# Layer 2's scores in a four-layer graph network: eight strands a partition, q rows in PSUM, a ring of six

## Chip, cores and metric

One core of one Trainium2 chip. The metric is the device time of one execution of the whole program, in microseconds (us).

## The reference, cut to what matters

Four graph layers run one after the other over 6250 nodes with 128 features and 100000 edges, sorted by target `dst`; each edge has a source, a target and one of 32 types. The change lies in layer 2, which is this:

```python
q = (x @ Wq_w + Wq_b)[dst]
Wk1, Wk2, Wk3 = jnp.split(Wk_w, 3, axis=0)
k_node = x @ Wk1
k_rel = (W_r.mean(axis=-1)) @ Wk2
v_rule = rule_emb[rule_ids] @ Wk3
k_base = k_node[src] + k_rel[edge_type] + Wk_b
scores = (jnp.sum(q * k_base, axis=-1)[:, None] + q @ v_rule.T) * scale
...
proj = jnp.einsum('nd,rdo->nro', x, W_r)
msg = proj[src, edge_type] * attn_mean[:, None]
```

## The kernel before, in words

The edges, padded to 128 x 784, lie as 128 partitions of 784 columns (NC), edge p * 784 + j in partition p, column j. Earlier stages leave in device memory `table_k`, one row of 128 per node; `table_q`, one row of 164 per node (QROW: 128 of q, 32 products with the relations, 4 with the rules); and `spread_q`, one row of 164 per edge, which holds the row of the edge's target where a target's edges begin and zeros elsewhere. `order.keep` is 0 where a target begins and 1 elsewhere, so `row = row * keep + spread` walks along the columns and gives each edge its target's row without a gather.

`scores_and_projections` (L2259) does two unrelated things at a time. VectorE, POOL and SP make the scores: 49 iterations (STEPS) of a hardware loop, each of two halves `h` of U = 8 columns, with two buffers, one for each half. SP loads eight columns of `spread_q` (L2374). POOL issues eight indirect DMAs, each of which gathers one row of `table_k` for each of 128 partitions (L2365). VectorE walks the eight columns, each in two pieces of 82 that follow one another (L2302), waits for the gathered rows, multiplies them with the rows of q (L2306), picks the edge's type by comparing (L2307, L2310), copies the four rule products out (L2308), reduces (L2309, L2311), adds into `base` (L2312) and, as its last act of a half step, casts the eight indices for that half's next use (L2314). That cast raises `idx_ready[h]`, for which POOL and SP both wait. So the chain of one buffer is cast, gather, landing, product, cast.

Meanwhile TensorE and ScalarE make `proj`, all 32 projections of every node: 50 columns (NB), each of eight matmuls of 128x512 into the eight banks of PSUM (L2320). ScalarE copies a column of x into `fed` (L2344), empties the banks into halves of one buffer `proj` (L2340) and stores each half as 1024 KB on its own DMA queue (L2342); a half is written again only after its store has landed.

The stage ends with a barrier of all engines; the next one, the sum of layer 2's messages (`sum_strands`, L839), needs the scores and the projections. `sum_strands` serves layers 0, 1 and 2 (tiles l0z, l1z, l2z). It is written out without a loop: POOL gathers ahead in a ring of six turns of 16 gathers (L907), VectorE multiplies rows by factors that lie in PSUM (L940, L941) and walks four strands of a partition side by side (L881 into PSUM, L882 back), and SP stores each step of the sums, 128 x 4 pieces of 512 bytes, four such stores a turn (L916).

Two helpers set the waits: `hold` is a wait with an empty instruction behind it, and a `Chain` makes an operation wait for the one before it on the same engine.

## Time and profile before

| | us |
|---|---|
| median of 3 runs | 8002.83 |
| lowest and highest | 8002.13, 8011.8 |
| the profiled execution, its own time | 8044.48 |
| its span in the trace | 8042.6 |
| POOL busy in the span | 5394.5 (67%) |
| VectorE (DVE) busy | 3865.8 (48%) |
| ScalarE (ACT) busy | 681.2 (8%) |
| TensorE (PE) busy | 900.6 (11%) |

The page cuts the span into 40 slices of 201 us. The pass of layer 2's scores is the stretch from about 4284 to 5482 us, slices 22 to 28, the only ones in the second half in which TensorE is busy for long. A group's mean is the time of one instruction; "idle before" is what its engine waited just ahead of the group's instructions, with the releaser behind the arrow. "issue" means that the profile shows nothing that it waited for.

### The profile page before, as it was taken

What the parts mean: (1) busy time and instruction counts of PE and PEld (TensorE: products, weight loads), DVE (VectorE), ACT (ScalarE), POOL (GpSimd) and SP (SyncE); (2) the same over time, 40 slices, a digit from 0 to 9 for tenths busy, and PEclk for the clock granted to TensorE, in tenths of its full rate; (3) what the DMA queues carried; (4) which work ended last, traced back from release to release, by engine and by line L of the source; (5) the groups of instructions that cost most, each with busy time, mean ns of one, the idle gap of its engine ahead of it and who ended that gap; (6) DMA issues with size and microseconds to landing.
All of it is one profiled execution on the core that took longest, in us unless ns stands there. A gap on an engine that the chain in (4) does not pass through costs nothing. (4 is left out here: it accounts for less than half of the span.)

```text
span 8042.6 us, 25707 instructions
## 1 busy us (share of the span) xinstructions
PE 900.6 (11%) x3542; PEld 564.0 (7%) x3542; DVE 3865.8 (48%) x7789; ACT 681.2 (8%) x1577; POOL 5394.5 (67%) x5196
## 2 busy tenths in 40 slices
PE   7500000000000000000025555000000001000000
PEld 5500000000000000000012222000000001000000
DVE  8994445414444333333335666668333334336435
ACT  1021111000000010000013333000000003000002
POOL 0067777767777757777755666667777766767772
PEclk9999755555555555555567877555555555555555
DMA  2081000214333333333325666332333321323331
GB/s 50 1 309 27 2 2 2 55 22 108 98 98 96 96 87 104 94 94 94 94 65 193 241 244 234 104 103 78 103 94 94 94 79 56 83 81 122 98 87 57
DMA packets 564754, 772.37 MB, mean 96 GB/s; under 512 B 129867, under 2 KB 441217, under 8 KB 545001
## 3 DMA queue, kind: packets, MB, share of 16 engines
q0 software_dynamic: 166800, 284.15, 14.9%
q1 hardware_dynamic: 379572, 375.57, 14.7%
q10 hardware_dynamic: 18210, 111.02, 3.6%
q14 instruction: 144, 1.18, 0.0%
q8 instruction: 28, 0.46, 0.0%
HBM read 358.18 MB, written 412.16 MB: 96 GB/s over the span
## 5 line engine op out<-in xcount | busy, mean ns | idle before, releaser
L2365 POOL DMA_INDIRECT l2s_krow<-table_k,l2s_idx x784 | 775.6, 989 | 403.7 <-issue 259.7
L907 POOL DMA_INDIRECT l2z_rows<-proj,l2z_idx x784 | 849.1, 1083 | 262.3 <-issue 243.0
L907 POOL DMA_INDIRECT l1z_rows<-table,l1z_idx x784 | 826.4, 1054 | 279.8 <-issue 246.2
L907 POOL DMA_INDIRECT l0z_rows<-table,l0z_idx x784 | 833.8, 1063 | 256.9 <-issue 246.1
L756 POOL DMA_INDIRECT l3z_rows<-table,l3z_idx x784 | 800.5, 1021 | 281.2 <-issue 237.3
L1895 POOL DMA_INDIRECT first_sj<-scores,first_atdst x784 | 809.0, 1032 | 256.8 <-issue 256.8
L2302 DVE SCALAR_TENSOR_TENSOR l2s_qrow<-l2s_qrow,g_dokeep,l2s_zrow 128x82 f32<-128x82 f32 x1568 | 368.8, 299 | 188.6 <-DVE l2s_qrow L2302 128.2
L2320 PE MATMUL l2s_bank<-l2o_wr,l2s_fed 128*128 128x512 f32 x800 | 421.6, 687 | 310.7 <-ACT l2s_fed L2344 212.5
L732 DVE SCALAR_TENSOR_TENSOR l3z_acc<-l3z_acc,l3z_xx,l3z_msg 128x128 f32<-128x128 f32 x784 | 277.8, 354 | 241.7 <-DVE l3z_acc L732 135.8
L940 DVE TENSOR_TENSOR l1z_msg<-l1z_rows,l1z_factors 128x1024 f32<-128x1024 f32 (+1 forms) x50 | 60.0, 1200 | 647.9 <-DMA l1z_rows<-table,l1z_idx 647.9
L590 POOL DMA_INDIRECT spread_s<-first_rows,first_sostarti x50 | 65.3, 1307 | 447.7 <-POOLq L59 432.7
L940 DVE TENSOR_TENSOR l2z_msg<-l2z_rows,l2z_factors 128x1024 f32<-128x1024 f32 (+1 forms) x50 | 60.0, 1200 | 600.3 <-DMA l2z_rows<-proj,l2z_idx 599.9
L963 DVE TENSOR_TENSOR l0z_a<-l0z_rows,mid_sjd 128x64 f32<-128x64 f32 (+1 forms) x50 | 13.8, 277 | 594.5 <-DMA l0z_rows<-table,l0z_idx 594.5
L2340 ACT COPY l2s_proj<-l2s_bank 128x512 f32<-128x512 f32 x392 | 224.8, 588 | 447.6 <-PE l2s_bank L2320 174.7
L2306 DVE TENSOR_TENSOR l2s_prod<-l2s_krow,l2s_qrow 128x1024 f32<-128x1024 f32 x98 | 120.2, 1227 | 207.6 <-DMA l2s_krow<-table_k,l2s_idx 111.9
L2320 PEld LDWEIGHTS l2s_bank<-l2o_wr,l2s_fed 128*128 128x128 f32 x800 | 173.1, 223 | 558.9 <-issue 556.6
L243 DVE TENSOR_TENSOR prep_key<-prep_key 128x512 f32<-128x512 f32 x292 | 202.0, 692 | 5.9 <-DVE prep_key L222 0.5
L244 DVE TENSOR_TENSOR prep_key<-prep_key 128x512 f32<-128x512 f32 x292 | 201.4, 690 | 0.0
L803 DVE TENSOR_TENSOR l3z_e<-l3z_rows,l3h_sd 128x16 f32<-128x16 f32 (+1 forms) x50 | 9.0, 181 | 303.3 <-DMA l3z_rows<-table,l3z_idx 285.0
L252 DVE COPY_PREDICATED prep_pay<-sd_mask,prep_wide 128x512 f32<-128x512 int32 x77 | 69.7, 906 | 152.3 <-ACT prep_pay L301 73.6
L881 DVE TENSOR_TENSOR l2z_kept<-l2z_acc,l2z_keep 128x512 f32<-128x512 f32 x196 | 136.3, 696 | 9.8 <-issue 0.4
L881 DVE TENSOR_TENSOR l0z_kept<-l0z_acc,l0z_keep 128x512 f32<-128x512 f32 x196 | 136.3, 696 | 9.5
(566 smaller groups left out, 4222.7 us busy)
## 6 DMA issues: line engine op xcount, KB each, us to landing
proj<-l2s_proj ACTq DMA_DIRECT2D x100, 1024.0 KB
spread_q<-prep_zero SPq DMA_DIRECT2D x98, 656.0 KB
l2s_zrow<-spread_q SPq DMA_DIRECT2D x98, 656.0 KB
prefix<-l0z_acc SPq DMA_DIRECT2D x196, 256.0 KB
prefix<-l1z_acc SPq DMA_DIRECT2D x196, 256.0 KB
prefix<-l2z_acc SPq DMA_DIRECT2D x196, 256.0 KB
prefix<-l3z_acc SPq DMA_DIRECT2D x48, 1040.0 KB
first_sj<-scores,first_atdst POOLq DMA_INDIRECT x784
```

The lines of the kernel that those rows point to most:

```text
L243: v.tensor_tensor(new_lo, hi, lo, ALU.min).then_inc(self.ranked, 1)
L244: v.tensor_tensor(new_hi, hi, lo, ALU.max).then_inc(self.ranked, 1)
L732: v.scalar_tensor_tensor(acc[:, c, u, 0:D], sum_before(k, u)[:, 0:D], w.factor(k, lo, u), msg[:, u], ALU.mult, ALU.add).then_inc(summed, 1)
L756: nc.gpsimd.indirect_dma_start(out=rows[:, k % RING, u, :], out_offset=None, in_=table, in_offset=bass.IndirectOffsetOnAxis(ap=idx[:, lo + ...
L881: chain(v.tensor_tensor(kept[:], last, bc_last(keep[:, lo + u], D), ALU.mult))
L907: nc.gpsimd.indirect_dma_start(out=rows[:, k % RING, c * (hi - lo) + u, :], out_offset=None, in_=table, in_offset=bass.IndirectOffsetOnAxi ...
L1895: nc.gpsimd.indirect_dma_start(out=sj[:, j, :], out_offset=None, in_=g.scores0, in_offset=bass.IndirectOffsetOnAxis(ap=at_dst[:, j:j + 1], ...
L2302: chain.add(v.scalar_tensor_tensor(qrow[:, h, u, w], prev, order.keep[:, bass.ds(i * 16 + 8 * h + u, 1)], zrow[:, h, u, w], ALU.mult, ALU. ...
L2306: chain.add(v.tensor_tensor(prod[:], krow[:, h], qrow[:, h, :, 0:D], ALU.mult))
L2320: nc.tensor.matmul(bank[k][:], fed[:], wr[:, k * wide:(k + 1) * wide], start=True, stop=True).then_inc(multiplied, 1)
L2340: nc.scalar.copy(proj[:, k * wide:(k + 1) * wide], bank[k][:]).then_inc(copied, 1)
L2365: nc.gpsimd.indirect_dma_start(out=krow[:, h, u, :], out_offset=None, in_=g.table_k, in_offset=bass.IndirectOffsetOnAxis(ap=idx[:, h, u:u ...
```

## The change

Only `scores_and_projections` changes; all loops in it are written out.

- Each partition's 784 columns become eight strands of 98 columns (ROWS8, STEPS8). A step takes one column of each strand, so the walk has 98 steps of one multiplication by `keep` and one addition, both on 8 x 164 elements, with the rows `qrow` in PSUM and always in place. The first rows of the eight strands are gathered into `q0`.
- `krow` is a ring of six steps (KRING). All indices are cast at the start; POOL waits for the product of six steps before (`used`).
- `zrow` is a ring of three loads (ZRING), each of two steps (ZSTEPS): 128 x 8 pieces of 2 x 164 elements.
- Type products and q.k products lie in one tile `prod` and are summed by one reduction.
- TensorE reads x's columns where they lie, uses four banks in a ring, and waits only for the copy of four matmuls before. ScalarE no longer copies columns.

```diff
@@ -2256,123 +2256,107 @@
         mm.then_inc(self.turned, 1)
+ROWS8 = 8
+STEPS8 = NC // ROWS8
+KRING, ZRING, ZSTEPS = 6, 3, 2
+BANKS = 4
 def scores_and_projections(nc, name, g, order, base, qv, xT, wr):
...
+    parts, wide = 8, TYPES * D // 8
     with Space(nc, name) as s:
-        krow = s.sb("krow", [P, 2, U, D])
-        zrow = s.sb("zrow", [P, 2, U, QROW])
-        qrow = s.sb("qrow", [P, 2, U, QROW])
...
+        krow = s.sb("krow", [P, KRING, ROWS8, D])
+        zrow = s.sb("zrow", [P, ZRING, ROWS8, ZSTEPS, QROW])
+        q0, qrow = s.sb("q0", [P, ROWS8, QROW]), s.ps("qrow", [P, ROWS8, QROW])
+        pick, prod = s.sb("pick", [P, ROWS8, TYPES]), s.sb("prod", [P, ROWS8, D + TYPES])
+        idx, first = s.sb("idx", [P, NC], I32), s.sb("first", [P, ROWS8], I32)
         proj = s.sb("proj", [P, TYPES * D])
...
+        bank = [s.ps(f"bank{k}", [P, wide]) for k in range(BANKS)]
+        vs, asked, begun, summed, used = (s.sem(n) for n in ("vs", "asked", "begun", "summed", "used"))
+        multiplied, copied = s.sem("multiplied"), s.sem("copied")
         stored = [s.sem(f"stored{h}") for h in range(2)]
...
+        got = [s.sem(f"got{r}") for r in range(KRING)]
+        zgot = [s.sem(f"zgot{r}") for r in range(ZRING)]
+        def step(ap, k):
+            return ap.rearrange("p (c j) -> p c j", c=ROWS8)[:, :, k]
         with s.block() as block:
             @block.vector
             def _(eng):
                 v = nc.vector
                 chain = Chain(eng, vs)
...
-                        for u in range(U):
...
-                                chain.add(v.scalar_tensor_tensor(qrow[:, h, u, w], prev, order.keep[:, bass.ds(i * 16 + 8 * h + u, 1)],
-                                                                 zrow[:, h, u, w], ALU.mult, ALU.add))
...
-                        hold(eng, got[h], i * (16 * U) + 16 * U)
...
-                        v.tensor_tensor(base[:, c], part[:, 0], part[:, 1], ALU.add).then_inc(used[h], 1)
-                        hold(eng, used[h], i + 1)
-                        v.tensor_copy(idx[:, h], g.src[:, bass.ds(i * 16 + 16 + 8 * h, U)]).then_inc(idx_ready[h], 1)
+                v.tensor_copy(first[:], step(g.dst[:, 0:NC], 0))
+                v.tensor_copy(idx[:], g.src[:, 0:NC]).then_inc(asked, 1)
+                eng.wait_ge(begun, 16 * ROWS8)
+                chain(v.tensor_copy(qrow[:], q0[:]))
+                for k in range(STEPS8):
+                    m = k // ZSTEPS
+                    if k % ZSTEPS == 0:
+                        eng.wait_ge(zgot[m % ZRING], 16 * (m // ZRING + 1))
+                    chain.add(v.tensor_tensor(pick[:], bc_mid(g.iota[:, 0:TYPES], ROWS8), bc_last(step(g.type[:], k), TYPES), ALU.is_equal))
+                    chain(v.tensor_tensor(qrow[:], qrow[:], bc_last(step(order.keep[:], k), QROW), ALU.mult))
+                    v.tensor_tensor(qrow[:], qrow[:], zrow[:, m % ZRING, :, k % ZSTEPS], ALU.add).then_inc(summed, 1)
+                    eng.wait_ge(summed, k + 1)
+                    chain.add(v.tensor_tensor(prod[:, :, D:D + TYPES], qrow[:, :, D:D + TYPES], pick[:], ALU.mult))
+                    chain.add(v.tensor_copy(qv[:].rearrange("p a (c j) -> p c j a", c=ROWS8)[:, :, k], qrow[:, :, D + TYPES:QROW]))
+                    eng.wait_ge(got[k % KRING], 16 * ROWS8 * (k // KRING + 1))
+                    v.tensor_tensor(prod[:, :, 0:D], krow[:, k % KRING], qrow[:, :, 0:D], ALU.mult).then_inc(used, 1)
+                    chain.until()
+                    eng.wait_ge(used, k + 1)
+                    chain(v.tensor_reduce(step(base[:], k), prod[:], AX, ALU.add))
             @block.tensor
             def _(pe):
...
-                        nc.tensor.matmul(bank[k][:], fed[:], wr[:, k * wide:(k + 1) * wide], start=True, stop=True).then_inc(multiplied, 1)
...
-                    hold(pe, feed, i + 1)
...
+                for n in range(NB * parts):
+                    if n >= BANKS:
+                        pe.wait_ge(copied, n - BANKS + 1)
+                    i, k = n // parts, n % parts
+                    nc.tensor.matmul(bank[n % BANKS][:], xT[:, i, :], wr[:, k * wide:(k + 1) * wide], start=True, stop=True).then_inc(multiplied, 1)
             @block.scalar
             def _(act):
                 table = g.proj.rearrange("(p b r) f -> p (b r f)", b=NB, r=TYPES)
...
-                    nc.scalar.copy(fed[:], xcol(xT, i + 1)).then_inc(feed, 1)
+                half, part_wide = parts // 2, TYPES * D // 2
+                for n in range(NB * parts):
+                    i, k = n // parts, n % parts
+                    h = k // half
+                    if i and k % half == 0:
+                        act.wait_ge(stored[h], i * 16)
+                    act.wait_ge(multiplied, n + 1)
+                    nc.scalar.copy(proj[:, k * wide:(k + 1) * wide], bank[n % BANKS][:]).then_inc(copied, 1)
+                    if k % half == half - 1:
+                        act.wait_ge(copied, n + 1)
+                        lo = i * (TYPES * D) + h * part_wide
+                        act.dma_start(table[:, lo:lo + part_wide], proj[:, h * part_wide:(h + 1) * part_wide]).then_inc(stored[h], 16)
                 for h in range(2):
                     act.wait_ge(stored[h], 16 * NB)
...
             @block.gpsimd
             def _(pool):
...
-                        hold(pool, idx_ready[h], i + 1)
-                        for u in range(U):
...
+                pool.wait_ge(asked, 1)
+                for c in range(ROWS8):
+                    nc.gpsimd.indirect_dma_start(out=q0[:, c, :], out_offset=None, in_=g.table_q,
+                                                 in_offset=bass.IndirectOffsetOnAxis(ap=first[:, c:c + 1], axis=0)).then_inc(begun, 16)
+                for k in range(STEPS8):
+                    if k >= KRING:
+                        hold(pool, used, k - KRING + 1)
+                    for c in range(ROWS8):
+                        j = c * STEPS8 + k
+                        nc.gpsimd.indirect_dma_start(out=krow[:, k % KRING, c, :], out_offset=None, in_=g.table_k,
+                                                     in_offset=bass.IndirectOffsetOnAxis(ap=idx[:, j:j + 1], axis=0)).then_inc(got[k % KRING], 16)
             @block.sync
             def _(sp):
-                z = g.spread_q[0:EP, :].rearrange("(p j) w -> p (j w)", j=NC)
...
-                        hold(sp, idx_ready[h], i + 1)
-                        sp.dma_start(zrow[:, h].rearrange("p u w -> p (u w)"),
-                                     z[:, bass.ds(i * (2 * U * QROW) + h * U * QROW, U * QROW)]).then_inc(zgot[h], 16)
+                z = g.spread_q[0:EP, :].rearrange("(p c j) w -> p c (j w)", c=ROWS8, j=STEPS8)
+                for m in range(STEPS8 // ZSTEPS):
+                    if m >= ZRING:
+                        sp.wait_ge(summed, ZSTEPS * (m - ZRING + 1))
+                    sp.dma_start(zrow[:, m % ZRING].rearrange("p c j w -> p c (j w)"),
+                                 z[:, :, m * ZSTEPS * QROW:(m + 1) * ZSTEPS * QROW]).then_inc(zgot[m % ZRING], 16)
 def layers1_to_3(nc, g, O, a, out):
```

## Rows read from the trace of the kernel before

**Rows 1.** Timeline, first us of the pass: start, length, engine, line; idle before in brackets.
```profile
4284.40 0.15 DVE L2286 CAST l2s_first<-g_dst 128x1 int32<-128x1 f32 x1 [15.66 <-PEq L59]
...
4285.16 0.98 POOL L2359 DMA_INDIRECT l2s_qrow<-table_q,l2s_first  x1 [12.57 <-DVE l2s_part L2289]
...
4290.85 1.38 DVE L2302 SCALAR_TENSOR_TENSOR l2s_qrow<-l2s_qrow,g_dokeep,l2s_zrow 128x82 f32<-128x82 f32 x6 [5.96 <-DMA l2s_qrow<-table_q,l2s_first]
```

**Rows 2.** Timeline, end of the pass.
```profile
5464.51 0.95 POOL L2365 DMA_INDIRECT l2s_krow<-table_k,l2s_idx  x1 [0.30 <-issue]
...
5481.88 0.17 DVE L2314 CAST l2s_idx<-g_src 128x8 int32<-128x8 f32 x1
```

**Rows 3.** Windows: stretch and length; busy us (count); PE clock, DMA share, GB/s.
```profile
4284.40:5482.00 1197.60, 421.63 (x800) 173.07 (x800) 752.89 (x2356) 244.34 (x450) 776.56 (x785) 0.68 0.55 186
4287.00:5003.00 716.00, 419.59 (x799) 172.03 (x797) 440.10 (x1382) 241.70 (x445) 459.42 (x465) 0.80 0.69 241
5010.00:5464.00 454.00, 0.00 (x0) 0.00 (x0) 295.58 (x926) 1.17 (x2) 308.98 (x314) 0.50 0.36 106
```

**Rows 4.** POOL's groups, whole run: busy us, mean ns, idle before and its causes.
```profile
L907 POOL DMA_INDIRECT l1z_rows<-table,l1z_idx x784 | 826.4, 1054 | 279.8 <-issue 246.2 <-DVE l1z_idx L670 33.6
L2365 POOL DMA_INDIRECT l2s_krow<-table_k,l2s_idx x784 | 775.6, 989 | 403.7 <-issue 259.7 <-DVE l2s_idx L2314 140.2 <-DMA l0z_rows<-table,l0z_idx 2.5
```

**Rows 5.** Tile l2s_krow: count, minimum/median/maximum ns, first and last start.
```profile
L2365 POOL DMA_INDIRECT l2s_krow<-table_k,l2s_idx x784: 940/947/1992, 4286.4 to 5464.5; - x196
```

**Rows 6.** Waits of POOL in the pass: us in total, times, longest.
```profile
POOL l2s_krow L2365 <- issue: 259.7, 754, 7.2
POOL l2s_krow L2365 <- DVE l2s_idx L2314: 140.2, 28, 9.7
```

**Rows 7.** Timeline of a gather beside VectorE's product.
```profile
4823.54 1.23 DVE L2306 TENSOR_TENSOR l2s_prod<-l2s_krow,l2s_qrow 128x1024 f32<-128x1024 f32 x1 [6.04 <-issue]
...
4824.25 1.34 POOL L2365 DMA_INDIRECT l2s_krow<-table_k,l2s_idx  x1 [0.30 <-issue]
```

**Rows 8.** VectorE's groups by form, whole run: busy us, mean ns, idle before.
```profile
L2302 DVE SCALAR_TENSOR_TENSOR l2s_qrow<-l2s_qrow,g_dokeep,l2s_zrow 128x82 f32<-128x82 f32 x1568 | 368.8, 299 | 188.6 <-DVE l2s_qrow L2302 128.2 <-issue 34.0 <-DMA l2a_b<-in_L_gnn_b_dram 20.1
...
L881 DVE TENSOR_TENSOR l2z_kept<-l2z_acc,l2z_keep 128x512 f32<-128x512 f32 x196 | 136.3, 696 | 9.8 <-issue 0.4
...
L2306 DVE TENSOR_TENSOR l2s_prod<-l2s_krow,l2s_qrow 128x1024 f32<-128x1024 f32 x98 | 120.2, 1227 | 207.6 <-DMA l2s_krow<-table_k,l2s_idx 111.9 <-issue 56.5 <-DMA l2a_b<-in_L_gnn_b_dram 25.6
...
L2307 DVE TENSOR_TENSOR l2s_pick<-g_iota,g_type 128x256 f32<-128x256 f32 x98 | 41.3, 421 | 0.0
...
L867 DVE COPY l2z_keep<-g_dokeep 128x784 f32<-128x784 f32 x1 | 1.4, 1371 | 0.0
```

**Rows 9.** Timeline in layer 1's sum: gathers beside SP's stores, and beside L940.
```profile
3383.26 1.94 POOL L907 DMA_INDIRECT l1z_rows<-table,l1z_idx  x1 [0.35 <-issue]
3383.44 4.88 SPq L916 DMA_DIRECT2D prefix<-l1z_acc  x4
...
3385.50 1.79 POOL L907 DMA_INDIRECT l1z_rows<-table,l1z_idx  x1 [0.30 <-issue]
...
3387.60 1.10 POOL L907 DMA_INDIRECT l1z_rows<-table,l1z_idx  x1 [0.30 <-issue]
...
3391.80 0.95 POOL L907 DMA_INDIRECT l1z_rows<-table,l1z_idx  x1 [0.30 <-issue]
...
3516.01 1.22 DVE L940 TENSOR_TENSOR l1z_msg<-l1z_rows,l1z_factors 128x1024 f32<-128x1024 f32 x1 [10.15 <-DMA l1z_rows<-table,l1z_idx]
3516.05 0.95 POOL L907 DMA_INDIRECT l1z_rows<-table,l1z_idx  x1 [0.30 <-issue]
```

**Rows 10.** Timeline: a store of half a column, and ScalarE's wait for it.
```profile
4801.35 0.33 ACTq L2342 DMA_DIRECT2D proj<-l2s_proj  x1
...
4809.71 2.06 ACT L2340 COPY l2s_proj<-l2s_bank 128x512 f32<-128x512 f32 x4 [3.21 <-DMA proj<-l2s_proj]
```

**Rows 11.** DMA queues in the pass: packets, MB, share of 16 engines.
```profile
q10 hardware_dynamic: 14400, 104.86, 21.9%
```

More of the change, by code:

```diff
@@ L2316, in _ @@
             @block.tensor
             def _(pe):
-                def column():
-                    for k in range(banks):
-                        nc.tensor.matmul(bank[k][:], fed[:], wr[:, k * wide:(k + 1) * wide], start=True, stop=True).then_inc(multiplied, 1)
-                for i in range(STEPS):
-                    hold(pe, feed, i + 1)
-                    column()
-                pe.wait_ge(feed, NB)
-                column()
+                for n in range(NB * parts):
[3 more added lines that the diff above has]
+                    nc.tensor.matmul(bank[n % BANKS][:], xT[:, i, :], wr[:, k * wide:(k + 1) * wide], start=True, stop=True).then_inc(multiplied, 1)
@@ L2345, in _ @@
                 for h in range(2):
                     act.wait_ge(stored[h], 16 * NB)
-                    for k in range(4 * h, 4 * h + 4):
-                        act.wait_ge(multiplied, 8 * (NB - 1) + k + 1)
-                        nc.scalar.copy(proj[:, k * wide:(k + 1) * wide], bank[k][:]).then_inc(copied, 1)
-                    act.wait_ge(copied, 8 * (NB - 1) + 4 * h + 4)
-                    lo = (NB - 1) * TYPES * D + h * part_wide
-                    act.dma_start(table[:, lo:lo + part_wide], proj[:, h * part_wide:(h + 1) * part_wide]).then_inc(stored[h], 16)
@@ L2353, in _ @@
-                for h in range(2):
-                    act.wait_ge(stored[h], 16 * (NB + 1))
             @block.gpsimd
             def _(pool):
-                pool.wait_ge(fi, 1)
-                nc.gpsimd.indirect_dma_start(out=qrow[:, 1, U - 1, :], out_offset=None, in_=g.table_q,
-                                             in_offset=bass.IndirectOffsetOnAxis(ap=first[:, 0:1], axis=0)).then_inc(fg, 16)
-                for i in range(STEPS):
-                    for h in range(2):
-                        hold(pool, idx_ready[h], i + 1)
-                        for u in range(U):
-                            nc.gpsimd.indirect_dma_start(out=krow[:, h, u, :], out_offset=None, in_=g.table_k,
-                                                         in_offset=bass.IndirectOffsetOnAxis(ap=idx[:, h, u:u + 1], axis=0)).then_inc(got[h], 16)
+                pool.wait_ge(asked, 1)
```

49 lines of the change are left out of this document (removed).

## The prediction

> **What bounds the kernel now.** I first read the page's table by engine and its list of costliest groups, to see which engine works in the pass that is changed; then windows of busy time cut at the pass and at the two halves of it. The pass is the stretch from VectorE's first cast at 4284.40 us to the end of its last one at 5482.05 [rows 1, 2]: 1197.6 us. TensorE and ScalarE work only in its first 716 us; in the rest PE's busy time is 0.00 [rows 3]. So the projections do not set the end. POOL is busiest, 776.56 us, VectorE 752.89 [rows 3], neither full: they wait for each other. The list of POOL's groups shows the 784 gathers of k at 989 ns in the mean, 775.6 us, and 403.7 us idle between them [rows 4]; their sum, 1179.3 us, fills the time from the first gather (4286.4) to the end of the last one (5464.51 + 0.95 = 5465.46) [rows 2, 5]. POOL is thus the path, and the question is what lies in its idle time.
>
> The table of waits answers it: 259.7 us are "issue" and 140.2 us in 28 waits are for VectorE's cast of the next eight indices (L2314) [rows 6]. That cast stands last in a half step, behind the product that needs the gathered rows. With two buffers, POOL fills one while VectorE works on the other, and a late landing holds both. The "issue" part is mostly the step between two gathers, 0.30 us each time [rows 7]: 784 x 0.30 = 235 us. So 403.7 - 235 = 169 us are real waiting. Of the busy part, 784 x 0.947 (the median) = 742 us [rows 5] is the gather itself, and 33 us come on top. Rows 7 show why: a gather begun 0.71 us into the 1.23 us of L2306, whose two inputs both lie in SBUF, took 1.34 us, the 0.52 that L2306 had left and 0.82 more.
>
> **The change part by part.** Each term is for the profiled execution, span 8042.6 us and own time 8044.48; that is 41.6 us (0.5%) over the median of the runs, 8002.83, so a gain found here is taken off the median at 0.995 of its size.
>
> Head. Before, POOL fetches one first row of q and starts k 2.0 us into the pass. After, VectorE casts 8 first indices and 784 source indices (under 1.4 us: a copy of 784 elements took 1.37 [rows 8]; I take 1.3 with the start), and POOL fetches eight rows, 8 x 1.25 = 10.0. Head 11.3 us, 9.3 more.
>
> Gathers of k. The same 784, issued without a cast between them; POOL now waits only for the product of six steps back. 784 x 0.947 + 783 x 0.30 = 977.4 us, and 92 waits at a step's head that are long met. Such a met wait shows 0.35 idle for 0.30 [rows 9]: 92 x 0.05 = 4.6. Eight gathers then come every 10.0 us. This assumes that VectorE needs less than that for a step and that the rows land within five steps, 50 us.
>
> VectorE. The sixteen scalar_tensor_tensor of a half step (299 ns each, 4.8 us, and 1.9 us of gaps [rows 8]) and the casts go. A step is now two operations on 128x1312 with qrow in PSUM, the product on 1024, a reduction from 1280, two on 256, and a copy of 32. From 421 ns for 256 elements and 1227 for 1024 [rows 8] an element costs 1.05 ns over 0.15 fixed: 1312 elements 1.53 us, the reduction from 1280 at the same rate 1.49. A step: 2 x 1.53 + 1.23 + 1.49 + 2 x 0.42 + 0.19 (the copy, taken at under half of the 256) = 6.8 us, with gaps 7. No row has a tensor that is both read and written in PSUM. Below: an operation that writes PSUM (L881) takes 696 ns for 512, no more than one in SBUF [rows 8]. Above: the copy of 784 elements into PSUM at 1371 ns is 1.75 ns an element [rows 8], which makes the two 2.3 us each and the step 8.4. I take 6.8, as L881 is the nearer row; even 8.4 lies under POOL's 10.0, so either costs nothing. If that cover went, every microsecond over 10.0 would cost 98. VectorE's new waits (for zrow, for krow) queue only its own later work behind them, and POOL sees them only through the ring of six.
>
> Contention with POOL. The product and the two 1312 operations now have one input in PSUM. Rows 9 hold such a case: a gather begun 0.04 us into L940 (rows in SBUF, factors in PSUM) took 0.95. So the 33 us go. The one-hot of the types keeps two SBUF inputs, 0.42 us in each 10.0: a gather starts every 1.25, so one in three such operations catches one, at about 0.2 us each: 98 x 0.07 = 7 us. Bounds 0 and 41 (all of 98 x 0.42).
>
> Loads of zrow on SP's queue. 98 transfers of 128 pieces of 5248 bytes become 49 of 1024 pieces of 1312, asked for up to six steps ahead. SP has nothing else queued. But SP's small pieces seem to reach POOL elsewhere: in layer 1's sum, SP stores 512 pieces of 512 bytes four times a turn, and the gathers beside those stores take 1.94, 1.79, 1.10 and two more like it, then 0.95 again [rows 9], while VectorE's operations there have one SBUF input. Over that stage the mean is 1054 ns [rows 4]: 784 x 0.107 = 84 us for 196 stores, 0.43 us a store or 0.84 ns a piece. In the pass as it is, with few large pieces, next to no such gathers appear. For 49 loads: nothing if stores alone do it, 21 us by the load, 42 by the piece, 84 if a kilobyte-sized piece counts double. I take 42.
>
> Transfers together. In the first 716 us they keep the 16 engines 0.69 busy at 241 GB/s [rows 3]; full would be about 349. After: zrow 656 KB and k 512 KB a step of 10.0 us, 67 and 52 GB/s. The projections store halves of 1 MB; a half sent at 4801.35 was home at 4809.71, 8.4 us [rows 10]. Four copies (about 3.4 us) and that trip repeat every 11.8 us, 2 MB: 178 GB/s. Sum 297, 0.85 of full. Removing ScalarE's copy of a column and TensorE's wait for it so shortens the projections from 716 to about 590 us, which gains nothing, as POOL works to the end of about 1050. The cost of the denser traffic is taken as 0, since six steps of k and up to six of zrow cover a landing; the bound above is a rival.
>
> Tail. Before, VectorE is 16.6 us behind POOL's last gather (5465.46 to 5482.05). After, it is one step behind: the landing, 4.7 us at the most (the first q row, its gather over at 4285.16 + 0.98 = 4286.14, was used at 4290.85 [rows 1]), product 1.23, reduction 1.49: 7.5 us.
>
> Sum: 11.3 + 977.4 + 4.6 + 7 + 42 + 7.5 = 1050 us for 1197.6, a gain of 148, 147 on the median: **7855 us**.
>
> **The rivals.** (a) The floor: the small pieces of a load cost POOL nothing. Sum 1050 - 42 = 1008, time 7814. For it: the gathers in this pass beside SP's loads. Against it: layer 1's rows 9. The Trainium skill, "SBUF — State Buffer", Who interferes with whom, says that a transfer has ports of its own and only VectorE and GpSimd block each other, VectorE only with two SBUF inputs or in a two-port mode; by that rule this rival holds. Rows 7 agree with its second half; the slow gathers of rows 9 speak against the first. Chance 0.22.
>
> (b) Transfers become the bound while the projections run: zrow comes at 1312 bytes a piece against store packets of some 7 KB (104.86 MB in 14400 [rows 11]), and if the projections take the room, steps stay at today's 716 / 465 x 8 = 12.3 us for about 590 us. That is 48 steps for 59, 11 x 10.0 = 110 us lost: gain 38, time about 7965. It decides when the transfer share reaches 1.0; the 0.85 above speaks against it. Chance 0.13.
>
> (c) Slower: VectorE becomes the bound, because reading and writing qrow in one PSUM tile costs three times a plain operation. Two at 4.6 us make the step 13.0: 98 x 13.0 + 11 + 8 = 1293, 95 more, time 8097. It decides from 12.0 us a step. The dearest PSUM row, 1.75 ns an element, gives only 8.4. Chance 0.05.
>
> (d) The ring does not free POOL: what held it was the room for its outstanding gathers, not the cast, so the 169 us return as "issue". Time about 8002 + 1050 + 169 - 1198 = 8024. Against it: layer 1's 784 gathers run with a ring of six turns and 246 us of "issue", 0.31 each [rows 4], with none of these stalls. Chance 0.05.
>
> **How the numbers follow.** The forecast has 0.55; the chances of (a), (b), (c), (d) are above. The range, 7805 to 7960, holds the forecast with its bounds (84 for 42 and 41 for 7 give 7931; neither gives 7807), (a), and half of (b). About 0.2% is what a measurement here can tell, 16 us. Faster: forecast, (a), (b), 0.90. Slower: (c) and most of (d), 0.07. Same: a (d) that returns in part, 0.03.
>
> **What would show it.** Right: gathers of k at a median of 0.947, 0.30 between them, POOL's long waits gone; VectorE's step near 7 us with waits for krow; the last product within 8 us of the last gather; projections done hundreds of microseconds before the end. For the 42 us: gathers over 1.05 us once in sixteen, beside SP's loads and not beside a two-input operation. Wrong: VectorE without idle time, waits of VectorE for zrow in the first half, or POOL idle over 1 us again.

## The result, and the profile after

The kernel after the change takes 8090.25 us (median of 6 runs, 8083.41 to 8101.81), the kernel before 8007.2 beside it: ratio 1.0104, 95% interval [1.0091, 1.0117]. That is 83 us, 1.0%, **slower**, where 147 us faster was forecast, and above the whole range of 7805 to 7960. The profiled execution has a span of 8109.4 us and an own time of 8111.19.

The groups of the stretch from 4300 to 5600 us (busy us, mean ns | idle before and what ended it) answer to [rows 4, 8]:

```profile
L2349 POOL DMA_INDIRECT l2s_krow<-table_k,l2s_idx x784 | 800.8, 1021 | 277.2 <-issue 277.2
L2318 PE MATMUL l2s_bank<-l2o_wr,l2o_xT 128*128 128x512 f32 x800 | 585.7, 865 | 706.9 <-issue 540.6 <-ACT l2s_proj L2330 150.1 <-PEq L59 16.0
L2330 ACT COPY l2s_proj<-l2s_bank 128x512 f32<-128x512 f32 x400 | 230.8, 586 | 1061.7 <-remote 609.4 <-issue 366.3 <-PE l2s_bank L2318 48.9
L2302 DVE TENSOR_TENSOR l2s_qrow<-l2s_qrow,l2s_zrow 128x1312 f32<-128x1312 f32 x98 | 150.2, 1533 | 3.4
L2301 DVE TENSOR_TENSOR l2s_qrow<-l2s_qrow,g_dokeep 128x1312 f32<-128x1312 f32 x98 | 149.4, 1525 | 0.0
L2307 DVE TENSOR_TENSOR l2s_prod<-l2s_krow,l2s_qrow 128x1024 f32<-128x1024 f32 x98 | 119.6, 1221 | 401.8 <-DMA l2s_krow<-table_k,l2s_idx 352.1 <-issue 49.6
```

POOL's line is what was wanted: no long wait, 277 us idle for 404 [rows 4]. VectorE waits for rows of k. But ScalarE's 400 copies have 1062 us of idle time ahead of them, 976 of it put down to "remote" and "issue", to no engine's work. Where that lies is seen in the tile rows (least/median/largest ns, first and last start) and in windows of the pass (busy us and count of PE, PEld, DVE, ACT, POOL; PE clock, DMA share, GB/s):

```profile
L2330 ACT COPY l2s_proj<-l2s_bank x400: 585/585/620, 4311.5 to 5586.0; 128x512 f32<-128x512 f32 x134
L2349 POOL DMA_INDIRECT l2s_krow<-table_k,l2s_idx x784: 940/945/1754, 4320.3 to 5397.1; - x196
```

```profile
4400.00:4500.00 100.00, 37.34 (x36) 9.01 (x36) 66.54 (x70) 10.53 (x18) 75.57 (x81) 0.50 0.52 170
...
5300.00:5400.00 100.00, 37.19 (x36) 9.01 (x36) 59.32 (x64) 10.53 (x18) 71.93 (x71) 0.50 0.37 120
5400.00:5500.00 100.00, 85.00 (x181) 35.37 (x181) 2.41 (x2) 52.97 (x93) 0.00 (x0) 0.86 0.58 237
```

The pass begins at 4309.39. Its gathers end at 5398 and its scores at 5402.5, after 1093 us; the projections go on to 5586.5, after **1277 us**.

In the kernel before, the last of their copies began at 5014.3 (the first row below), so they took 730 us, 716 of them in the window of [rows 3], and ended 467 us ahead of the scores; now they end 184 us behind, and the next stage waits. The pass is thus 80 us longer than before (1277 for 1197.6), nearly all of the 83.

The windows show a fixed pace: 18 copies and 36 records of PE (two a matmul, called half matmuls below) in every 100 us, one matmul in 5.6 us, at a granted clock of 0.50, the lower of its two levels (1.2 GHz), whatever else varies. Some 25 us after the last gather a matmul takes about 0.86 us again. The pace does not need SP's loads of `zrow`: they are over by 5345, and it holds beside the gathers alone (the second row below, of the kernel after).

```profile
L2349 ACT COPY l2s_proj<-l2s_bank x8: 586/586/586, 4995.0 to 5014.3; 128x512 f32<-128x512 f32 x8
...
5345.00:5398.00 53.00, 18.66 (x18) 4.50 (x18) 32.50 (x35) 5.84 (x10) 38.75 (x39) 0.50 0.27 87
```

A timeline from within (start, length, engine; idle before in brackets):

```profile
4800.48 0.58 ACT L2330 COPY l2s_proj<-l2s_bank 128x512 f32<-128x512 f32 x1 [4.97 <-issue]
...
4801.12 2.07 PE L2318 MATMUL l2s_bank<-l2o_wr,l2o_xT 128*128 128x512 f32 x2 [3.48 <-issue]
...
4806.77 0.59 ACT L2330 COPY l2s_proj<-l2s_bank 128x512 f32<-128x512 f32 x1 [5.70 <-issue]
...
4807.41 2.07 PE L2318 MATMUL l2s_bank<-l2o_wr,l2o_xT 128*128 128x512 f32 x2 [4.21 <-issue]
```

Each matmul starts 0.05 us after a copy ends and looks done 2.07 us later, and yet ScalarE waits. With four banks the copy at 4806.77 is of a matmul issued four copies earlier, so the results come 5.6 us apart, and the modelled ends of PE hide it.

### The profile page after: what moved, and what is told of

The parts are those of the page before. It is cut to its first block and busy times, and to the rows that moved or that the text cites. A ratio compares the mean times of both kernels' runs of the same rounds, so it can differ in the third digit from the quotient of the medians.

```text
span 8109.4 us, 23155 instructions
## 1 busy us (share of the span) xinstructions
PE 1063.3 (13%) x3542; PEld 565.9 (7%) x3542; DVE 3768.0 (46%) x6122; ACT 667.4 (8%) x1527; POOL 5421.7 (67%) x5203
## 5 line engine op out<-in xcount | busy, mean ns | idle before, releaser
L2349 POOL DMA_INDIRECT l2s_krow<-table_k,l2s_idx x784 | 800.8, 1021 | 277.2 <-issue 277.2
L2318 PE MATMUL l2s_bank<-l2o_wr,l2o_xT 128*128 128x512 f32 x800 | 585.7, 865 | 706.9 <-issue 540.6
L940 DVE TENSOR_TENSOR l1z_msg<-l1z_rows,l1z_factors 128x1024 f32<-128x1024 f32 (+1 forms) x50 | 60.0, 1200 | 648.6 <-DMA l1z_rows<-table,l1z_idx 648.6
L940 DVE TENSOR_TENSOR l2z_msg<-l2z_rows,l2z_factors 128x1024 f32<-128x1024 f32 (+1 forms) x50 | 60.0, 1200 | 599.4 <-DMA l2z_rows<-proj,l2z_idx 599.0
L2318 PEld LDWEIGHTS l2s_bank<-l2o_wr,l2o_xT 128*128 128x128 f32 x800 | 176.7, 251 | 1115.5 <-issue 886.4
L2302 DVE TENSOR_TENSOR l2s_qrow<-l2s_qrow,l2s_zrow 128x1312 f32<-128x1312 f32 x98 | 150.2, 1533 | 3.4
L2310 DVE TENSOR_REDUCE l_base<-l2s_prod 128x8 f32<-128x1280 f32 x98 | 145.9, 1489 | 10.8 <-DVE l2s_prod L2307 0.5
L267 PE MATMUL sd_turn<-g_ident,prep_key 128*128 128x128 f32 x112 | 27.5, 426 | 929.8 <-remote 860.3
```

The costliest lines, as they stand in the source:

```text
L940: chain.add(self.v.tensor_tensor(msg[:, 0:half], rows[:, 0:half], bc_last3(factor[:, 0:half], D), ALU.mult))
L2302: v.tensor_tensor(qrow[:], qrow[:], zrow[:, m % ZRING, :, k % ZSTEPS], ALU.add).then_inc(summed, 1)
L2310: chain(v.tensor_reduce(step(base[:], k), prod[:], AX, ALU.add))
L2318: nc.tensor.matmul(bank[n % BANKS][:], xT[:, i, :], wr[:, k * wide:(k + 1) * wide], start=True, stop=True).then_inc(multiplied, 1)
L2349: nc.gpsimd.indirect_dma_start(out=krow[:, k % KRING, c, :], out_offset=None, in_=g.table_k, in_offset=bass.IndirectOffsetOnAxis(ap=idx[:, ...
```

## The experiments

All are edits of the kernel after the change; of the longer ones only the lines that carry the question are shown, and "..." marks what is left out. "Projections" is the time from the first matmul to the end of the last copy. Times of one run each stand beside the kernel before on the same chip: 8034 us for the first four runs, 8014 for the next four, then 8065 (median of ten), 8104 and 8064 (median of seven). Those ten lie between 8041 and 8118, so single times differ by chance by as much as many of the effects here; the argument goes by the length of the projections and the pace inside the trace.

**First question: the place of the rows of q, or the ring.** P stands for VectorE's work in PSUM slowing the matmuls.

```diff
-        q0, qrow = s.sb("q0", ...), s.ps("qrow", [P, ROWS8, QROW])
+        q0, qrow = s.sb("q0", ...), s.sb("qrow", [P, ROWS8, QROW])
```


> The changed kernel with qrow in SBUF instead of PSUM, all else kept. The projections of the changed kernel take from 4309 to 5587 us, 1277 us or 25.5 a column, 5.6 us from one copy of ScalarE to the next, while POOL's gathers are done 190 us earlier. Theory P: VectorE's work on qrow in PSUM slows the matmuls that TensorE has under way into other banks. Then here the projections take 716 us or less and end before the gathers. Theory R: a ring of four banks in which each matmul waits for one copy settles into a slow lockstep by itself. Then they still take about 1270 us. Both: VectorE's operations on qrow have two SBUF inputs again, so gathers lengthen, by up to 2.6 us a step (operations of 1.5, 1.5 and 1.2 us against a gather every 1.25), and the pass of POOL takes 1080 to 1340 us.

The second run makes TensorE's wait an instruction of its own, the third has one bank more, the fourth waits at every fourth matmul only.

```diff
-                        pe.wait_ge(copied, n - BANKS + 1)
+                        hold(pe, copied, n - BANKS + 1)
```


> The changed kernel with an empty instruction behind each of TensorE's waits, so that the wait is not carried by the matmul (the kernel before waits so). Theory P (VectorE's PSUM work slows the matmuls): no change, projections about 1277 us, time within 0.5% of the changed kernel. Theory R (lockstep of the ring of four): no change either. Theory W: a wait that the matmul itself carries holds back the completions of those before it. Then the projections take 716 us or less, and the pass ends with the gathers, 185 us earlier than in the changed kernel.

```diff
-BANKS = 4
+BANKS = 5
```


> The changed kernel with five banks in TensorE's ring, qrow still in PSUM (all eight banks are then used). Theory P: nothing changes, about 5.6 us a matmul and 1277 us. Theory R: with one more bank the lockstep loosens; 5.6 us a matmul become 5.6 x 4 / 5 = 4.5 or less, projections 1020 us or less, and the pass ends with the gathers near 1090 us.

```diff
-                    if n >= BANKS:
-                        pe.wait_ge(copied, n - BANKS + 1)
+                    if n >= BANKS and n % BANKS == 0:
+                        pe.wait_ge(copied, n)
```


> The changed kernel with TensorE waiting once for all four copies of a half column and then issuing four matmuls without a wait between them (waits on copied only where n is a multiple of four). Theory P: matmuls are as slow as before, 5 us or more each, projections 1200 us or more. Theory R or W: no lockstep of single matmuls is left; a half column is four matmuls of 0.86 to 1.7 us and the copies behind them, 5 to 9 us, projections 500 to 900 us, the pass ends with the gathers near 1090 us after its start, 185 us earlier than in the changed kernel.

With the rows in SBUF: 8026.1 us, projections 449 us. A window of it, and its gathers:

```profile
4400.00:4500.00 100.00, 85.25 (x187) 36.25 (x188) 52.93 (x56) 51.37 (x96) 79.25 (x69) 0.97 0.92 338
```
```profile
L2349 POOL DMA_INDIRECT l2s_krow<-table_k,l2s_idx x784 | 899.2, 1147 | 238.9 <-issue 238.9
```

TensorE is 0.85 busy at a clock of 0.97, and the gathers pay 98 us more than after, as VectorE's operations have two inputs in SBUF again. The other three: 8120.4, 8131.6 and 8156.0 us, projections 1273, 1274 and 1317. In bursts of four, the copies still came one by one, 5.6 us apart (4804.74, 4810.59, 4816.94, 4821.79). So neither the ring nor the wait does it; P stood, as far as these runs go. Nor is it the written-out code as such: the run with the rows in SBUF has the same instructions for TensorE.

**Second: reads or writes, TensorE or ScalarE.** One run each for VectorE's reads of PSUM alone, for the walk alone, for ScalarE's copies and for TensorE's matmuls alone.

```diff
-                    chain(v.tensor_tensor(qrow[:], qrow[:], bc_last(step(order.keep[:], k), QROW), ALU.mult))
-                    v.tensor_tensor(qrow[:], qrow[:], zrow[...], ALU.add).then_inc(summed, 1)
+                    chain.until()
+                    v.tensor_copy(first[:, 0:1], zrow[:, m % ZRING, 0, k % ZSTEPS, 0:1]).then_inc(summed, 1)
```


> Leaves out the walk's multiply and add (L2301, L2302), so the scores are wrong; VectorE now only reads PSUM, in three operations of a step (424, 201 and 1221 ns, 1.85 us of the step's 11). Theory PA (any access of VectorE to PSUM slows the completions of TensorE's matmuls): a ScalarE copy still comes several us after the one before while VectorE works, 3 to 5.6 us, and the projections take 700 to 1270 us. Theory PW (VectorE's writing to PSUM does it): the projections end in 440 to 500 us, with copies about 1.1 us apart.

```diff
-                    ... prod[:, :, D:D + TYPES], qrow[:, :, D:D + TYPES], pick[:], ...
+                    ... prod[:, :, D:D + TYPES], q0[:, :, D:D + TYPES], pick[:], ...
-                    ... [:, :, k], qrow[:, :, D + TYPES:QROW]))
+                    ... [:, :, k], q0[:, :, D + TYPES:QROW]))
-                    ... krow[:, k % KRING], qrow[:, :, 0:D], ...
+                    ... krow[:, k % KRING], q0[:, :, 0:D], ...
```


> Only the walk (L2301, L2302: 1525 and 1533 ns) is in PSUM; the three readers take the strands' first rows from SBUF instead, so the scores are wrong. Theory PA: the copies come every 4 to 5.6 us, the projections last 1000 to 1270 us. Theory PW: the same 5.6 us, since the writes are all still there. If only the reads mixed into the step cost (theory PR), the projections fall to 440 to 500 us. This run tells PR from the others, the run with reads alone tells PA from PW.

```diff
-                for n in range(NB * parts):
-                    if n >= BANKS:
-                        pe.wait_ge(copied, n - BANKS + 1)
+                for n in range(BANKS):
...
-                    act.wait_ge(multiplied, n + 1)
+                    act.wait_ge(multiplied, min(n + 1, BANKS))
```


> TensorE does four matmuls and is then still; ScalarE makes all its copies from those four banks without waiting for more, so the projections are wrong; VectorE's work in PSUM is as after the change. Theory T (TensorE's matmuls are what VectorE's work in PSUM slows): the copies run at about 0.6 to 0.9 us each, held only by the stores, and end within 300 to 480 us. Theory S (ScalarE's reading of PSUM is what is slowed): the copies still come every 4 to 5.6 us, over 1000 to 1270 us.

```diff
-                    if n >= BANKS:
-                        pe.wait_ge(copied, n - BANKS + 1)
...
-                    act.wait_ge(multiplied, n + 1)
-                    nc.scalar.copy(...)
+                    act.wait_ge(multiplied, NB * parts)
+                    if i == 0:
+                        nc.scalar.copy(...)
...
```


> TensorE makes all its matmuls without waiting for anyone; ScalarE copies eight banks once, after the last, and stores them, so the projections are wrong; VectorE's work in PSUM is as after the change. Theory T: the last matmul is done no sooner than about 1000 us after the first, 2.5 us or more a matmul, although no wait is left on TensorE, and ScalarE's first copy starts then. Theory S: TensorE ends within 330 to 700 us (0.86 us a matmul at full clock, 1.72 at half).

Reads alone and walk alone: 8093.4 and 8095.4 us, projections 1276 and 1276, one and the same pace. A cost by amount of PSUM traffic would have told 1.85 us a step from 3.06; this was the first sign against P. The copies alone took 540 us (7911.5 us), longer than the 300 to 480 expected, but nearly all of ScalarE's idle time stands ahead of the first copy of a half, where a store must have landed; within a half the copies follow one another at once, and the spacing of 5.6 us is gone. The matmuls alone took 1255 us (8348.1). Timeline of the latter:

```profile
4830.91 1.01 PE L2316 MATMUL l2s_bank<-l2o_wr,l2o_xT 128*128 128x512 f32 x1 [2.49 <-issue]
4833.02 1.01 PE L2316 MATMUL l2s_bank<-l2o_wr,l2o_xT 128*128 128x512 f32 x1 [1.09 <-issue]
4835.82 1.01 PE L2316 MATMUL l2s_bank<-l2o_wr,l2o_xT 128*128 128x512 f32 x1 [1.79 <-issue]
4838.61 1.01 PE L2316 MATMUL l2s_bank<-l2o_wr,l2o_xT 128*128 128x512 f32 x1 [1.79 <-issue]
```

Nothing is waited for, and a half matmul starts every 2.1, 2.8 or 3.5 us: steps of 0.70, on the mean 2.8. So it is TensorE itself that is held (theory T).

**Third: when.** The first run keeps the rows in SBUF until the projections are through; the second has them in SBUF throughout and one small read of PSUM a step; the third goes from PSUM to SBUF after 20 steps.

```diff
+LATE = 42
...
-                chain(v.tensor_copy(qrow[:], q0[:]))
+                qrow = q0
                 for k in range(STEPS8):
...
+                    if k == LATE:
+                        chain(v.tensor_copy(late[:], q0[:]))
+                        qrow = late
```


> The rows of q stay in SBUF for the first 42 steps, and move to PSUM for the other 56, when TensorE has no matmul left. Theory M (TensorE falls into a slow mode of one matmul in 5.6 us only while VectorE also uses PSUM): the projections end about 450 us after the pass began, as with the rows in SBUF throughout; gathers cost 1.15 us in the first 42 steps and 1.02 in the others; the scores end after 42 x 11.6 + 56 x 11.0 + 13 = 1116 us and with them the pass, some 82 us sooner than before the change: 7915 to 7945 us where the kernel before takes 8007, ratio 0.988 to 0.993. Theory L (the slow mode comes from TensorE's own dense start in the four banks, and VectorE's place only shifted its chance): copies 5.6 us apart appear here as well, and the time is above 8000 us.

```diff
-        q0, qrow = s.sb("q0", ...), s.ps("qrow", ...)
+        q0, spot, qrow = s.sb("q0", ...), s.ps("spot", [P, ROWS8]), s.sb("qrow", ...)
...
+                v.tensor_copy(spot[:], q0[:, :, 0])
                 chain(v.tensor_copy(qrow[:], q0[:]))
                 for k in range(STEPS8):
...
+                    v.tensor_copy(first[:], spot[:])
```


> The rows of q in SBUF, plus one read of eight elements a partition from a PSUM bank of its own by VectorE at the start of each step, some 0.1 to 0.2 us in 11. Theory M0 (any touch of PSUM by VectorE beside TensorE's matmuls brings the slow mode): copies 5.6 us apart, projections over 1200 us. Theory MA (an amount of it is wanted; reads of 1.85 us in 11 were enough): projections in 440 to 500 us as with the rows in SBUF.

```diff
+EARLY = 20
...
+                qrow = early
                 chain(v.tensor_copy(qrow[:], q0[:]))
                 for k in range(STEPS8):
...
+                    if k == EARLY:
+                        chain(v.tensor_copy(q0[:], early[:]))
+                        qrow = q0
```


> The other way round: PSUM for the first 20 steps, SBUF for the other 78. Theory M: one matmul in 5.6 us from some 20 us after VectorE's first use of PSUM until some 20 us after its last, then full pace: about 40 matmuls done in the first 220 us, the other 350 or so in 390 us, projections end about 620 us after the start, before the scores (13 + 20 x 11 + 78 x 11.6, 1138 us). Theory B (once TensorE is in the slow mode, its waiting for ScalarE keeps it there): the copies stay 5.6 us apart to the end, over 1200 us.

The first: 7975.74 us, ratio **0.9891 [0.9856, 0.9925]**, faster than the kernel before and, with the ratios to it compared, than the one after. Projections 473 us; the pass about 1105 (4306.7 to the last reduction at some 5412). That is within what theory M gave (0.988 to 0.993), and the mark of theory L, a slow pace here too, did not appear. The small read changed nothing: 8035.3 us, projections 449. The third speaks against theory M: slow to the end of the gathers though VectorE was in SBUF from step 20, 8180.3 us, projections 1276. Theory B falls too, as the full pace came back once the gathers had ended. Windows of it:

```profile
4400.00:4450.00 50.00, 18.67 (x18) 4.51 (x18) 36.23 (x39) 5.28 (x9) 37.74 (x40) 0.50 0.51 169
...
4900.00:5000.00 100.00, 37.34 (x36) 9.02 (x36) 55.82 (x59) 10.32 (x18) 78.91 (x70) 0.50 0.46 155
...
5500.00:5600.00 100.00, 98.34 (x229) 42.95 (x227) 0.00 (x0) 65.88 (x116) 0.00 (x0) 1.00 0.74 305
```

The second row has the same work on VectorE and POOL as the SBUF run's window above, and a fifth of its matmuls. So P was at most half of the story: something keeps the slow pace that is not VectorE's place.

**Fourth: what keeps it.** The first three start with 20 steps in PSUM, and the two with VectorE at work then go to SBUF, as the run before; of those three only what comes on top is shown. The last is the run that goes from SBUF to PSUM, now at step 10, and its edit is shown against that run.

```diff
...
+                    if k >= EARLY:
+                        v.tensor_copy(base[:, k:k + 1], zrow[...]).then_inc(summed, 1)
+                        eng.wait_ge(got[k % KRING], 16 * ROWS8 * (k // KRING + 1))
+                        v.tensor_copy(base[...], krow[...]).then_inc(used, 1)
+                        continue
```


> PSUM for the first 20 steps; from step 20 on VectorE does two operations of one element a partition a step and nothing else, so the scores are wrong from there (base and qv are set to zero ahead); the gathers go on. Theory V (VectorE's work, in either memory, is what keeps TensorE in the slow mode once VectorE's work in PSUM has brought it on): TensorE returns to its full pace about 20 us after step 20, some 250 us after the start, and the projections end after about 250 + 350 x 1.1 = 640 us. Theory G (the gathers keep it): one matmul in 5.6 us until the gathers end, projections over 1200 us.

```diff
-                    eng.wait_ge(got[k % KRING], ...)
+                    if k < EARLY:
+                        eng.wait_ge(got[k % KRING], ...)
...
-                for k in range(STEPS8):
+                for k in range(EARLY):
                     if k >= KRING:
                         hold(pool, used, k - KRING + 1)
```


> PSUM for the first 20 steps, SBUF for the others; from step 20 on there are no gathers of k, VectorE multiplies by rows of k that stay from before and runs on without waiting, about 6.8 us a step, so the scores are wrong from there. Theory V: the slow mode lasts until VectorE is through, 220 + 78 x 6.8 = 750 us after the start, and the projections end some 20 us and 270 x 0.9 us later, about 1020 us. Theory G: TensorE returns to full pace some 20 us after step 20, projections end about 600 to 650 us after the start.

```diff
                     if n >= BANKS:
                         pe.wait_ge(copied, n - BANKS + 1)
+                    if n == 96:
+                        pe.wait_ge(summed, 60)
```


> PSUM for the first 20 steps, SBUF for the others, gathers and VectorE's work as they are; TensorE stops before its matmul 96 and goes on when VectorE has done 60 steps (about 700 us after the start). Theory H (the slow mode is a state that ends when TensorE is at rest, and only VectorE's work in PSUM brings it on): after the rest TensorE runs at full pace beside VectorE in SBUF, copies about 1.1 us apart, the projections end about 700 + 304 x 1.12 = 1040 us after the start, before the scores. Theory K (kept by the work of the other engines): one matmul in 5.6 us again until they end, projections at about 1140 + 200 = 1350 us or more.

```diff
-LATE = 42
+LATE = 10
```


> SBUF for the first 10 steps, PSUM for the others, with TensorE's matmuls under way at full pace when VectorE moves. Theory M (VectorE's work in PSUM beside TensorE's matmuls brings the slow mode whenever it comes): full pace for about 130 us, then within some 30 us one matmul in 5.6 us until VectorE is through; about 115 matmuls early, the projections end after 1250 us. Theory F (only the first 30 us of the pass, when all engines start together, can bring it on): full pace throughout, projections in about 450 us.

VectorE stopped: 8099.3 us, projections 1272, the pace unchanged beside a VectorE 2% busy; theory V falls. A window of it:

```profile
4700.00:4800.00 100.00, 37.08 (x36) 9.02 (x36) 1.93 (x18) 10.55 (x18) 74.74 (x72) 0.50 0.47 154
```

Gathers stopped (the last began at 4502.2): full pace from 4529.6, 27 us later, beside a VectorE 97% busy and with SP's loads still running (windows):

```profile
4500.00:4520.00 20.00, 6.69 (x7) 1.97 (x8) 12.10 (x13) 2.34 (x4) 2.50 (x3) 0.50 0.41 133
4520.00:4540.00 20.00, 14.06 (x24) 5.13 (x24) 19.38 (x22) 7.16 (x13) 0.00 (x0) 0.66 0.65 226
4540.00:4560.00 20.00, 16.48 (x38) 6.58 (x36) 19.38 (x22) 8.31 (x16) 0.00 (x0) 1.00 0.95 325
```

That run took 7600.0 us, its projections 623. After TensorE's rest of 235 us (timeline):

```profile
4973.29 10.84 PE L2325 MATMUL l2s_bank<-l2o_wr,l2o_xT 128*128 128x512 f32 x18 [234.66 <-DVE l2s_q L2307]
4984.46 1.12 PE L2325 MATMUL l2s_bank<-l2o_wr,l2o_xT 128*128 128x512 f32 x2 [0.33 <-issue]
4988.67 1.46 PE L2325 MATMUL l2s_bank<-l2o_wr,l2o_xT 128*128 128x512 f32 x2 [3.08 <-issue]
4994.28 2.07 PE L2325 MATMUL l2s_bank<-l2o_wr,l2o_xT 128*128 128x512 f32 x2 [4.16 <-issue]
```

Eleven us of normal work, then the slow pace again, with VectorE in SBUF; theory H falls. The run took 8146.4 us, projections 1294. From about 5320 in this run, while SP's last loads of zrow went out (until 5341), the copies came closer with the gathers still running, which theory K does not explain. The last run (8106.7 us, projections 1205) was at full pace until 4448, 12 us after VectorE's move, then slow: so it can come on in mid-course, and theory F falls.

**Fifth: is PSUM needed at all.** The first run does for all steps what the run with VectorE stopped did from step 20; the second has no gathers of k; the third has one bank.

```diff
-                chain(v.tensor_copy(qrow[:], q0[:]))
...
                 for k in range(STEPS8):
...
+                    v.tensor_copy(base[:, k:k + 1], zrow[...]).then_inc(summed, 1)
+                    eng.wait_ge(got[k % KRING], 16 * ROWS8 * (k // KRING + 1))
+                    v.tensor_copy(base[...], krow[...]).then_inc(used, 1)
+                    continue
```


> VectorE does two operations of one element a partition a step from the pass's start and nothing else, none of it in PSUM, so the scores are wrong; gathers, matmuls and copies as after the change. Theory N (the slow pace comes of the gathers running undisturbed beside TensorE's dense matmuls; VectorE's place only decides whether the gathers are disturbed, 0.97 or 1.15 us each): one matmul in 5.6 us within 20 to 60 us of the start until the gathers end, projections over 1200 us. Theory M (VectorE's work in PSUM is needed to bring it on): full pace throughout, projections in 400 to 480 us.

```diff
-                    eng.wait_ge(got[k % KRING], ...)
-                    v.tensor_tensor(prod[:, :, 0:D], krow[:, k % KRING], qrow[:, :, 0:D], ...)
+                    v.tensor_tensor(prod[:, :, 0:D], q0[:, :, 0:D], qrow[:, :, 0:D], ...)
...
-                for k in range(STEPS8):
+                for k in range(0):
                     if k >= KRING:
                         hold(pool, used, k - KRING + 1)
```


> No gathers of k; VectorE multiplies by the first rows of q instead and runs its steps one behind the other, 6.8 us each, all of its rows in PSUM as after the change, so the scores are wrong. Theory N: full pace throughout, projections in 400 to 480 us, the scores end after some 98 x 6.8 = 670 us. Theory M: one matmul in 5.6 us within 60 us of the start until VectorE is through, projections end about 670 + 280 x 0.9 = 920 us after the start.

```diff
-BANKS = 4
+BANKS = 1
```


> The kernel after the change with one bank for TensorE's results instead of four: each matmul waits for the copy of the one before, about 0.9 to 1.7 us for the matmul and 0.75 us for the copy and its signals, 1.6 to 2.5 us each, 650 to 1000 us for 400, less than the scores' 1093. Theory D (TensorE's dense start is what brings on the slow pace, so at half the pace it doesn't come): projections end before the scores, and the time is about 8007 + 7 - (1197.6 - 1095) - 7.5 + 7.5 = 7905 to 7930 us, ratio 0.986 to 0.991. Theory N or M with no part for the pace: one matmul in 5.6 us again, ratio about 1.01.

Without VectorE, nothing of it in PSUM, a window of the first run:

```profile
4500.00:4600.00 100.00, 37.34 (x36) 9.02 (x36) 1.93 (x18) 10.55 (x18) 75.79 (x74) 0.50 0.50 167
```

Without gathers, VectorE 97% busy on its rows in PSUM, the second:

```profile
4500.00:4600.00 100.00, 82.36 (x173) 34.12 (x172) 96.93 (x105) 45.53 (x85) 0.00 (x0) 0.93 0.91 328
```

Projections 1278 and 455 us (8155.5 and 7523.2 us): M falls; N holds as far as the gathers go, while its other half, that they must be undisturbed, is not tested here. VectorE's use of PSUM is neither needed nor enough, nor are SP's loads enough, which go on in the second run; the gathers are needed. The third, 8497.3 us, ratio 1.0536 [1.0496, 1.0577], refutes D: at half of TensorE's pace the slow one comes on as well, 36 records in 100 us until the gathers end, and the ring of one then takes 2.75 us a matmul at a clock of 0.50 (windows):

```profile
5200.00:5300.00 100.00, 36.87 (x36) 8.54 (x35) 59.88 (x63) 9.96 (x17) 73.81 (x72) 0.50 0.45 146
...
5500.00:5600.00 100.00, 75.20 (x73) 18.56 (x74) 0.00 (x0) 21.10 (x36) 0.00 (x0) 0.50 0.23 95
```

## Why the prediction was wrong

**The step that failed** is "Transfers together": that the projections shorten "from 716 to about 590 us, which gains nothing". Its price of 0 was not a term sized wrongly; a mechanism was missing. I asked what the freed POOL would do to the transfers and to VectorE, and never what it would do to TensorE, which shares no semaphore with it. While the gathers ran, TensorE was held to one matmul in 5.6 us. 208 of the 400 copies were done when the scores ended after 1093 us, 19 in the first 28 us and then 18 in every 100; the others followed, soon at full pace, 1277 us in all where 590 had been expected. None of the signs of being wrong that the prediction lists appeared; of its signs of being right, the projections done hundreds of microseconds before the end did not. Without the hold the ring does better than the working: in the run with the rows in SBUF the same ring and stores took 449 us, 9.0 a column for 11.8.

The other steps, in the forecast's order. Head 11.3: 11.0 (4309.39 to 4320.35). Gathers of k: the median 0.945 for 0.947 and most gaps 0.30, but 78 of the 783 gaps were 0.37 to 0.86, so that the idle time is 277 us for 239.5. Contention and small pieces, 7 and 42 over the median: 800.8 - 784 x 0.945 = 60. Tail 7.5: 4.4 from the last gather's end. So 1093 for 1050, and had the projections stayed hidden, a gain of 105 instead of 148. That 60 comes near 49 is luck, as it does not come where the prediction put it. The first 161 gathers took 945 ns in the mean, with ten of SP's loads issued beside them; nearly all the excess, and the longer gaps, lie behind them. Layer 1's sum in the kernel before, from which the 42 us were taken, shows the same in its own first 160 gathers, with SP storing small pieces from 3005.83 on (third and fourth row, of the kernel before):

```profile
L2349 POOL DMA_INDIRECT l2s_krow<-table_k,l2s_idx x161 | 152.1, 945 | 49.1 <-issue 49.1
...
L2349 POOL DMA_INDIRECT l2s_krow<-table_k,l2s_idx x624 | 649.7, 1041 | 228.5 <-issue 228.5
...
L907 POOL DMA_INDIRECT l1z_rows<-table,l1z_idx x160 | 151.4, 946 | 82.1 <-issue 48.5 <-DVE l1z_idx L670 33.6
...
L907 POOL DMA_INDIRECT l1z_rows<-table,l1z_idx x625 | 676.0, 1082 | 198.0 <-issue 198.0
```

In the kernel after, 202 of the 784 gathers are over 1.05 us, one in four and not one in sixteen. VectorE is not the cause either: in the run in which it does next to nothing, the first 161 take 946 ns and all 784 in the mean 1043. What begins there is open.

VectorE's step was right: 1.53 + 1.53 + 0.42 + 0.20 + 1.22 + 1.49 + 0.43 = 6.8 us, and operations in PSUM cost what those in SBUF do (1525 and 1518 ns for L2301). Rival (c), with 8097 us, lies within 7 us of what was measured, and that is luck too: VectorE was not the bound. Rival (b) named the right place, the time while the projections run, but had the transfers as the bound, and their share in the slow stretch was 0.52 where it wanted 1.0; (a) and (d) did not happen.

The Trainium skill, "SBUF — State Buffer", Who interferes with whom, which rival (a) names, has a VectorE instruction with two SBUF inputs contend with a GpSimd instruction that reads SBUF. The trace agrees: 1147 ns a gather with the rows in SBUF, 1021 with them in PSUM, 98 us over the pass, and 1165 for 945 in the first 161 gathers alone.

**What is shown and what is open.** Shown: TensorE is what is slow; the gathers must run for it; VectorE's work in PSUM is not needed; with VectorE in SBUF from the pass's start the slow pace did not come on in three kernels (449, 449 and 473 us), although the same VectorE did not end it once it was there. That it is the disturbed gathers (1.15 us) that keep it from coming on is argued from these, not shown; a stretch of gathers slowed by other means was not tried. Whether SP's loads in small pieces are needed for it to come on was not tried. Loading of code is not shown to matter: in 250 us of the slow stretch (4450 to 4700 in the kernel after) four packets of instructions came in, while the half matmuls kept their even pace. Nor is it settled why the slow pace came back after TensorE's rest beside disturbed gathers, why it thinned out at 5320 there, or what ties POOL's gathers to TensorE. That the kernel before escaped it because its POOL stalls (28 waits, up to 9.7 us [rows 6]) and is disturbed is an inference as well.

## What to carry to other kernels

When a change lets one engine run without its stalls, look at the engines that share nothing visible with it: work that costs nothing because it is hidden has a slack, and the forecast should say by how much it may stretch before it is the end: here from 590 to 1050 us, by its own numbers, less than twice. A constant pace in windows of 100 us, the same whatever was varied, was here the sign of one engine held back, not of a wait; running each engine's part alone showed which one. And remove a contention in the stretch where it pays: the rows of q in SBUF for 42 steps and in PSUM for 56 kept the change and made it 1.1% faster than the kernel before.

## What the runs showed of the hardware

While POOL ran indirect gathers, one every 1.25 us at the median and every 1.37 to 1.40 in the mean, TensorE was held at one 128x512 fp32 matmul in 5.6 us (0.86 at full pace), at a granted clock of 0.50; with no wait left on TensorE, half matmuls began 0.70 us or a multiple of it apart. ScalarE's copies (585 ns) and VectorE's operations (1525 ns for L2301, 1518 in the run at full pace) kept their lengths. The half clock is not the cause by itself: in the run with one bank 36 records in 100 us became 72 to 74 at the same 0.50 once the gathers had ended. In the eleven runs with a ring of four or five banks that were slow from the start, the last closely spaced copy came 14 to 20 us after the first gather of k. The pace was there again 11 us after a pause of TensorE of 235 us, and ended 21 to 27 us after the last gather.
